# Turning the last group of a graph stage back two beats after its predecessor instead of four

**Trace summary.** How to read it: one execution, slowest core, us unless ns; L and a number is a source line. 1 busy time by engine, 2 the same in 40 slices (tenths; PEclk the granted TensorE clock), 3 DMA queues, 4 the chain that set the end, 5 groups by cost and what they waited for, 6 DMA issues and landing times.

```text
span 6760.4 us, 79703 instructions
## 1 busy us (share of the span) xinstructions
PE 6191.5 (92%) x27591; PEld 3702.6 (55%) x27592; DVE 2162.0 (32%) x8268; ACT 309.1 (5%) x843; POOL 4723.8 (70%) x4963
## 2 busy tenths in 40 slices
PE   0299965999999999899999999999999999999998
PEld 0299633555555555455555555555555555655555
DVE  8644641333222212222222233222223322222244
ACT  0000000000000000000000000000000000000000
POOL 1777777667667677677677676776767767677676
PEclk9755687999999999999999999999999999999999
DMA  9476344666766777688888888888888888888887
GB/s 351 150 311 275 93 132 126 200 207 194 208 193 202 212 206 225 202 293 289 285 289 288 294 296 278 287 283 289 289 298 291 286 284 289 281 290 291 304 292 228
DMA packets 582308, 1703.65 MB, mean 252 GB/s; under 512 B 163618, under 2 KB 325595, under 8 KB 479520
## 3 DMA queue, kind: packets, MB, share of 16 engines
q1 hardware_dynamic: 316850, 1337.89, 58.1%
q0 software_dynamic: 157712, 240.14, 12.3%
q10 hardware_dynamic: 107388, 120.98, 5.2%
HBM read 1476.44 MB, written 223.40 MB: 251 GB/s over the span
## 4 chain that ended last, share of the span: by engine, by line
PE 69%; POOL 12%; DMA 11%; issue 8%; DVE 1%; SPq 0%; POOLq 0%; ACT 0%; ACTq 0%; DVEq 0%
PE pwide L1064 35%; PE pwide L1060 20%; PE pstep L1093 9%; POOL counts L619 6%; DMA ring_f<-table,f_src 5%; POOL ring_f L662 5%; DMA counts<-lane_val,lane_idx 4%; DMA counts<-zz 2%; PE pwide L1151 1%; PE pwide L1150 0%; POOL weights L619 0%; PE pwide L1109 0%; POOL ring_f L635 0%; PE pwide L1146 0%; PE pwide L1074 0%
## 5 line engine op out<-in xcount | busy, mean ns | idle before, releaser
L662 POOL DMA_INDIRECT ring_f<-table,f_src x3492 | 3321.5, 951 | 1444.1 <-issue 909.9
L1064 PE MATMUL pwide<-room,acc 128*128 128x512 f32 (+1 forms) x3920 | 1765.1, 590 | 20.1 <-DMA room<-weights 20.1
L1064 PE MATMUL pwide<-room,hcur 128*128 128x512 f32 (+1 forms) x3136 | 1406.1, 588 | 0.0
L1093 PEld LDWEIGHTS pstep<-hot,ring_f 128*128 128x128 f32 x7272 | 999.8, 192 | 496.8 <-issue 355.7
L1628 DVE TENSOR_SCALAR hot<-iota,f_win,f_wgt 128x64 f32<-128x64 f32 x2916 | 730.4, 334 | 1539.5 <-PE pstep L1093 1533.7
L1064 PEld LDWEIGHTS pwide<-room,acc 128*128 128x128 f32 x3920 | 706.4, 192 | 656.8 <-issue 607.3
L1093 PE MATMUL pstep<-hot,ring_f 128*128 128x64 f32 x7272 | 972.0, 267 | 74.5 <-DMA ring_f<-table,f_src 73.4
L1060 PE MATMUL pwide<-room,hcur 128*128 128x512 bf16 (+1 forms) x3234 | 906.2, 367 | 80.0 <-DMA room<-counts 80.0
L1060 PE MATMUL pwide<-room 128*128 128x512 bf16 (+1 forms) x2695 | 974.1, 366 | 0.0
L619 POOL DMA_INDIRECT counts<-lane_val,lane_idx x724 | 712.7, 984 | 354.6 <-issue 202.2
L1064 PEld LDWEIGHTS pwide<-room,hcur 128*128 128x128 f32 x3136 | 563.0, 191 | 505.2 <-issue 465.5
(11 more groups left out here) (309 smaller groups left out, 2406.7 us busy)
## 6 DMA issues: line engine op xcount, KB each, us to landing
room<-weights SPq DMA_DIRECT2D x700, 1024.0 KB
room<-counts SPq DMA_DIRECT2D x600, 512.0 KB
room<-weights SPq DMA_DIRECT2D x156, 768.0 KB
weights<-zz SPq DMA_DIRECT2D x56, 1792.0 KB
counts<-zz ACTq DMA_DIRECT2D x44, 1568.0 KB, 8.5
ring_f<-table,f_src POOLq DMA_INDIRECT x3492
room<-weights SPq DMA_DIRECT2D x56, 512.0 KB
table<-acc ACTq DMA_DIRECT2D x56, 256.0 KB
```

Of the source, the lines that this page charges most:

```text
L662: pool.indirect_dma_start(out=ring_f[:, slot, :], out_offset=None, in_=rows_from[:, :], in_offset=bass.IndirectOffsetOnAxis(ap=f_src[:, c: ...
L1064: ins = pe.matmul(bank[:, 0:w * P], x_of(a)[:, first + o, :], room[:, n % SLOTS, o * w * P:(o + 1) * w * P], start=begins, stop=ends)
L1093: ins = pe.matmul(bank[:, low:low + WIN], row, one, start=begins, stop=ends and not own, skip_group_check=True)
```

**Old kernel.**

- median of 3 runs: 6760.11 us (6749.62 to 6764.83)
- the profiled execution: 6762.21 us, span 6760.4 us
- TensorE matmul busy: 6191.5 us, 92%
- GpSimd busy: 4723.8 us, 70%
- VectorE busy: 2162.0 us, 32%
- ScalarE busy: 309.1 us, 5%
- dense products of the hop stages (L1064): 3171.2 us busy
- gathers (L662): 3492, 3321.5 us busy, 951 ns each

**Task.**

```python
src, dst = edge_index                       # 6250 nodes, 106250 edges, sorted by dst
deg = segment_sum(edge_attr, dst, N)
dinv = where(deg > 0, rsqrt(deg), 0)
w = dinv[src] * edge_attr * dinv[dst]
for l in range(3):
    out = h @ W[l, 0]
    x = h
    for k in range(1, 4):                   # hop1, hop2, hop3
        x = segment_sum(w[:, None] * x[src], dst, N)
        out = out + x @ W[l, k]
    y = h + out + bias[l]
    h = relu(layernorm(y) * gamma[l] + beta[l])
# before it: a SAGE pair, a GCN with a 64-wide hidden layer, a GCN pair, each with x = layernorm(x + f(x))
```

**Patch.**

`Split.turns` lists the beats on which the groups of a stage are turned back. Before, each group stood at least GAP = 4 beats behind the one before it. Now the last group of every split stands at least NEXT = 2 behind.

```diff
 GAP = 4
+NEXT = 2
...
         self.turns = [self.order[0][0] + 1]
-        for o in self.order[1:]:
+        for o in self.order[1:-1]:
             self.turns.append(max(o[0] + 1, self.turns[-1] + GAP))
+        self.turns.append(max(self.order[-1][0] + 1, self.turns[-1] + NEXT))
```

**After the run.** Change in run time: -0.34%.

The changed kernel takes 6733.64 us (median of 10 runs, 6730.35 to 6741.78) against 6759.08 us before (10 runs, 6749.62 to 6765.23). The ratio is 0.9966, 95% interval 0.9956 to 0.9975: faster by 0.34%, some 25 us. The mean granted clock differs too, 0.945 before and 0.986 after, but that isn't the gain: the difference lies in the preparation (0.50 against 1.00 from 400 to 600 us), where TensorE was busy for 188.64 us in the one and 188.62 us in the other.

The account below looks back on a forecast made before the run. The prediction took GpSimd's gathers and the chain at each turn to bound the hop stages, not TensorE. It summed 28 us (hop1, hop2) and 5 us (hop3) to 33 us, subtracted a fifth, and forecast 6733 us, range 6715 to 6752.

Parts of the forecast that it names:

- The shift was worth two beats, 4.7 us: Last turn of hop stages, beat 142 to 140: transpose passes two beats of wide products, 5.5 products, 4.7 us earlier.
- All of it would arrive in the time at the six hop1 and hop2 turns, 28 us: Six turns after hop1 and hop2 stages: the whole 4.7 us gained at each, 28 us.
- the 33 us counted: Eight turns between hop stages: 28 us from hop1 and hop2 plus 5 us from hop3, before any deduction.
- After a hop3 only 2.3 us would be left, and TensorE would stall 2.4 us for ScalarE's copy: Two hop3 turns: copy waits for the previous group's normalising; 2.3 us left each, 5 us; TensorE stalls about 2.4 us.
- A fifth was taken off the 33 us: Whole sum: a fifth subtracted for turns where TensorE becomes the limit and table writes releasing GpSimd after 2.6 to 10.8 us.
- 14, 14 and 5 us: Gains counted by stage kind: hop1 and hop2 turns 28 us together, hop3 turns 5 us.
- GpSimd sets the period in all nine hop stages, by a chain of 28 us from its last gather to its next: Nine hop stages: gathers about 405 us plus a 28 us chain through copy, transpose and table write; period about 433 us.
- TensorE waited 72.6 us for gathers in all, so it could follow a shorter chain: Hop stages: TensorE's waits for gathers, 72.6 us in all, 8 us a stage, let it follow a shorter chain.
- The way to the other side: All eight turns: data not ready, TensorE stalls, table write no sooner, time 6775 us; chance of slower 0.05.

**Why the prediction was right, and where it was so for another reason.**

The main cause of the gain: moving the transpose of the last group two beats forward in TensorE's program order sent the last rows of the table out about 4.3 us earlier after the hop1 and hop2 stages and 2.3 us after the hop3 ones, and the next stage's gathers, which wait for these rows, started earlier. With the gathers freed from that wait (they read another tensor) the same change was worth nothing: 6663.4 us with four beats, 6668.0 us with two. With the turn moved two beats the other way, from four to six, the kernel took 6809.4 us. With the wait in place it took the kernel from 6759.1 to 6733.6 us.

- **The shift was worth two beats, 4.7 us (said: 5.5 wide products of 0.86 us).** Right, a little high. From the start of ScalarE's copy to the issue of the table write it took 10.55 us before and 6.34 us after at the last hop2 turn, 11.15 and 6.85 us at the last hop1 turn: 4.2 and 4.3 us. The trace shows 10 halves fewer ahead of the transpose, five products and not 5.5.
- **All of it would arrive in the time at the six hop1 and hop2 turns, 28 us.** Too high. With the change in the three hop1 stages alone the kernel was 9.8 us faster, in the three hop2 stages alone 8.8 us: 3.3 and 2.9 us a turn. The intervals of these two runs, 4 to 16 and 3 to 16 us, would each hold 14 us; the whole change, 25 us with an interval of 17 to 30, lies below the 33 us counted. One reason is visible: an earlier issue was partly given back by a later landing. After a hop1 the write released GpSimd 2.5 to 2.8 us after its issue with four beats and 3.3 to 4.5 us after it with two; at the first two hop2 turns it was 2.8 to 3.2 us with four and 3.8 to 6.5 us with two, over several kernels each.
- **After a hop3 only 2.3 us would be left, and TensorE would stall 2.4 us for ScalarE's copy.** Both right in the trace: the write went out 8.0 us after the copy before and 5.7 us now, and the stall was 2.58 us. With the hop3 stages alone changed the kernel took 6755.4 us against 6759.0, 3.7 us less with an interval that holds none. What the prediction didn't see there: the change took away waits for gathers at the first batches of the next stage (4.2 us before, 0.7 us after, at one such turn), and the stall cost clock besides. With the copy put ahead of the other group's normalising the stall vanished and the kernel took 6728.6 us, but some 2.4 us of that gain are at the end of the kernel, and the rest isn't clear of noise.
- **A fifth was taken off the 33 us for turns at which TensorE would become the limit and for the spread of the landing.** The resulting 6733 us was met, 6733.6 us. That closeness owes something to luck: the terms were 9.8, 8.8 and 3.7 us where 14, 14 and 5 us were counted, and what made them smaller was the landing growing with the earlier issue and not only its spread.
- **GpSimd sets the period in all nine hop stages, by a chain of 28 us from its last gather to its next.** This was read off one turn and holds only in part. At the end of a hop1 stage the last gather is issued 14 us before its edge products run, at that of a hop2 stage 5.6 us. TensorE still waited 0.7 us for the last gather at the end of one hop3 stage, with 5.8 us from its issue. So gathers limit the hop2 and hop3 stages; in a hop1 stage, which has twice the transposes and products per group at its turns, TensorE falls behind the gathers and limits itself. And the 28 us at that turn held a landing of 10.8 us; at the other two hop2 turns, with 2.8 and 2.9 us, it is 20 us. The trace of the kernel before shows the hop1 case, GpSimd's last gather and TensorE's last batch of that stage:

```profile
5868.36 1.00 POOL L662 DMA_INDIRECT ring_f<-table,f_src  x1 [0.30 <-issue]
...
5882.55 0.78 PE L1093 MATMUL pstep<-hot,ring_f 128*128 128x64 f32 x6
```

- **TensorE waited 72.6 us for gathers in all, so it could follow a shorter chain.** Right, and these waits are not all that it can win: with the gathers' wait for the table taken away the kernel was 101 us faster, while the idle time before edge products fell by 61.7 us. The rest is mostly in products whose recorded time is shorter, told below.
- **The way to the other side, a turn that meets data that isn't ready and a write that lands no sooner.** It came true in half at the two hop3 turns, where TensorE stalled; the write went out sooner nonetheless. In the kernel without the gathers' wait for the table, where an earlier write is worth nothing, that stall, 5.0 us in all, is what is left; the change took 4.6 us more there, which the noise could also make.

The Trainium skill, "DMA: Bandwidth & Descriptors", section on the anatomy of one DMA, puts the fixed cost of a transfer issued by GpSimd at about 2.0 us, most of it the receipt of the last write; by its fit 128 KB would take an estimated 2.3 us. These writes are issued by ScalarE, and from issue to GpSimd's restart the quickest took 2.05 to 2.8 us, which is near it. The 6 to 10.8 us of others are far above it. How busy the DMA engines are doesn't tell the two apart: their share was 0.50 in the landing of 2.05 us, but 1.02 in one of 2.57 us, and 0.87 to 1.06 in those of 6.0 us and more in the kernels before and after.

**What to carry to other kernels.**

When one engine's program order holds both bulk work and the small step that another engine waits for, place the small step by when its input is ready, stage by stage: two beats gave 25 us, and one beat after a hop2 some 8 us more by the medians. After a hop3 the input itself was late, so two beats left a stall of 2.6 us and no gain clear of noise. To learn whether a chain matters, take the dependency away by reading other data, and repeat the change there; that the 25 us were gone there settled what waits alone could not. Measure a landing at several turns and in several kernels before building a sum on one: here it ran from 2 to 11 us, and it grew when the write was issued earlier after a hop1 or hop2.

**What the runs showed of the hardware that was not expected.**

- **A wait of TensorE costs more than itself.** With 4.77, 0.64 and 1.15 us of waits the granted clock was 0.50 and six halves of wide products took 1061 ns each where they take 592 ns at 1.00. After one stall of 2.58 us the clock was 0.66 and 34 halves took 16.45 us; behind the same stall in the kernel with the later reload it stayed at 1.00 and they took 14.76 us. Over the kernel the products took 17.3 us less once the waits were 15.6 us shorter; without the table wait, 39.7 us less for 61.7 us of idle time. The Trainium skill, "TensorE: Matmul & The Clock Gate", part 1, has the array at 1.2 GHz after idling and at 2.4 GHz once it has been busy; the trace agrees with both levels (granted 0.50 and 1.00). Not all of the 17.3 us is shown to be the clock: edge products also wait inside their recorded durations, and no run separates the two.
- **The same write lands at very different times.** With one instruction stream at the first two hop2 turns, landings of 6.0 and 6.5 us in one profiled execution stood against 3.8 and 4.1 us in another. Two things move it: the place of the turn (after a hop1 2.5 to 2.8 us with four beats, 3.3 to 4.5 us with two), and at the last turn the reload of the kept activations (6.3 to 10.8 us in nine kernels with it, 3.7 and 4.6 us in the two that issue it later). What sets the rest is open.
